# Four transformer layers on eight cores: each GpSimd weight split of the MLPs as two instructions of 512 columns

## What was changed

The subtraction of a piece, one instruction over its 1,024 columns, becomes two over 512 columns each, one behind the other. The first signals an event of its own that nobody waits for; the second signals the event that the one before did. The pieces, their place in the plan and the work of every other engine stay as they are.

```diff
                     pieces = weight_pieces(s)
                     a_, b_ = pieces[k[0]]
                     gp.wait_ge(scalar.sem, scalar.at(("weights high", name, a_)))
-                    gp.tensor_tensor(wL[:, a_:b_], wM[:, a_:b_], wH[:, a_:b_].bitcast(F32), ALU.subtract) \
+                    mid = (a_ + b_) // 2
+                    gp.tensor_tensor(wL[:, a_:mid], wM[:, a_:mid], wH[:, a_:mid].bitcast(F32), ALU.subtract) \
+                        .then_inc(pool.sem, pool.mark(("weights half low", name, a_)))
+                    gp.tensor_tensor(wL[:, mid:b_], wM[:, mid:b_], wH[:, mid:b_].bitcast(F32), ALU.subtract) \
                         .then_inc(pool.sem, pool.mark(("weights split", name) if k[0] == len(pieces) - 1 else
                                                       ("weights low", name, a_)))
```

## What the kernel has to compute

```python
def _swiglu(h, w_m1, b_m1, w_m2, b_m2):        # layer 0, HID = 1024
    u = h @ w_m1 + b_m1
    a, b = (u[..., :HID], u[..., HID:])
    return jax.nn.silu(a) * b @ w_m2 + b_m2
...
h = jax.nn.gelu(x_norm2 @ W_mlp1 + b_mlp1)     # layers 2 and 3, MLP = 1024
h = h @ W_mlp2 + b_mlp2
x = x + gate_m[:, None] * h
```

## Where the time went without the edit

| what | value |
| --- | --- |
| time | 424.4 us (423.28 to 425.3) |
| the profiled execution | 424.73 us, span of its slowest core (core 6) 422.7 us |
| TensorE busy | 387.1 us (92%) |
| VectorE busy | 277.7 us (66%) |
| ScalarE busy | 240.3 us (57%) |
| GpSimd busy | 138.8 us (33%), 186 instructions |
| weight splits on GpSimd | 14, 33.2 us |
| splits that start at 52.44, 110.96, 191.10, 343.24 us | 2.35, 2.34, 2.38, 2.35 us |
| two `kc` products of VectorE from 343.86 us | 2.07 us |
| 36 norm instructions `ht` of VectorE, shortest / median / longest | 381 / 412 / 2501 ns |

### Its profile

The page is one execution under the profiler, slowest core; times in us unless marked ns, Lnnn a source line. Parts: engine busy times, 40 slices in busy tenths (PEclk is TensorE's granted clock), DMA queues, the critical chain, the costliest instruction groups (busy, mean ns, idle before and its releaser), DMA issues. The chain is left out here.

```text
span 422.7 us, 9107 instructions; the slowest of 8 cores (412.8 to 422.7 us)
## 1 busy us (share of the span) xinstructions
PE 387.1 (92%) x3251; PEld 305.2 (72%) x3251; DVE 277.7 (66%) x929; ACT 240.3 (57%) x524; POOL 138.8 (33%) x186
## 2 busy tenths in 40 slices
PE   7999988878799999897999999899999989998896
PEld 6976757666698999686764455687998755446786
DVE  2335529899959797475499994657886596214464
ACT  1299965276355345486447777647633756662551
POOL 6201665685780422775000001033304142002030
PEclk9799989899999999999899999999999995599999
DMA  6994800300000300502100000030302300000000
GB/s 191 321 340 168 287 17 0 126 2 1 2 2 0 126 2 13 199 2 88 38 2 2 4 3 2 2 126 2 126 2 88 125 1 3 3 0 2 2 0 26
DMA packets 8880, 25.85 MB, mean 61 GB/s; under 512 B 930, under 2 KB 4484, under 8 KB 7556
## 3 DMA queue, kind: packets, MB, share of 16 engines
q1 hardware_dynamic: 8836, 25.27, 18.0%
HBM read 24.90 MB, written 0.26 MB: 60 GB/s over the span
## 5 line engine op out<-in xcount | busy, mean ns | idle before, releaser
L1885 DVE TENSOR_REDUCE nm<-pad 128x1 f32<-128x512 f32 x96 | 59.7, 682 | 6.7 <-PE pad L2234 6.5
L1925 PE MATMUL pad<-ident 128*128 128x128 f32 x360 | 58.8, 300 | 3.9 <-POOL ident L1335 1.7
L1400 POOL TENSOR_SCALAR rstd<-mv 128x1 f32<-128x1 f32 x36 | 8.6, 239 | 159.2 <-DVE mv L1728 157.9
L1633 ACT ACTIVATE pr<-pad 128x512 f32<-128x512 f32 x96 | 51.0, 597 | 13.9 <-PE pad L2256 11.3
L1925 PEld LDWEIGHTS pad<-ident 128*128 128x128 f32 x360 | 50.8, 207 | 10.6 <-issue 2.7
L1463 POOL TENSOR_TENSOR wL<-wM,wH 128x1024 fp32r<-128x1024 f32 x14 | 33.2, 2369 | 29.1 <-ACT wH L1611 29.1
L1831 DVE TENSOR_REDUCE mx<-pad 128x8 f32<-128x512 f32 (+1 forms) x36 | 23.6, 683 | 21.4 <-PE pad L2041 11.4
L1993 PE MATMUL pad<-hT,wA 128*128 128x256 f32 (+1 forms) x152 | 35.7, 384 | 1.7 <-ACT hT L1478 1.5
L2273 PE MATMUL pad<-pr,vp 128*32 128x256 f32 x384 | 33.5, 440 | 0.0
L1993 PEld LDWEIGHTS pad<-hT,wA 128*128 128x128 f32 x152 | 27.7, 197 | 6.4 <-ACT hT L1478 2.1
L1478 ACT ACTIVATE hT<-pad,modT 128x256 f32<-128x256 f32 (+1 forms) x32 | 16.0, 554 | 27.1 <-PE pad L1971 18.7
(11 more groups left out here) (154 smaller groups left out, 900.4 us busy)
## 6 DMA issues: line engine op xcount, KB each, us to landing
mod_late<-in_modulations SPq DMA_DIRECT2D x4, 1024.0 KB, 17.3
wM<-in_L_xcond_w_m SPq DMA_DIRECT2D x1, 2048.0 KB, 16.4
wM<-in_L_xcond_W_mlp SPq DMA_DIRECT2D x2, 1024.0 KB, 8.0
wM<-in_L_xcond_fc_w SPq DMA_DIRECT2D x2, 1024.0 KB, 7.9
mod_early<-in_modulations SPq DMA_DIRECT2D x1, 1792.0 KB, 12.5
wM<-in_L_xcond_w_m SPq DMA_DIRECT2D x1, 1024.0 KB, 18.1
wA<-in_L_xcond_w_qkv SPq DMA_DIRECT2D x1, 768.0 KB, 8.5
wA<-in_L_xcond_W_qkv SPq DMA_DIRECT2D x1, 768.0 KB, 4.3
```

The source lines that it names most:

```text
L1633: act.activation(pr[:, pr_slot[who], :], whole(bank_of[who]), ACT.Exp, scale=SCALE) \
L1885: dve.tensor_reduce(nm[:, n % 2, r, m:m + 1], whole(bank_of[what, si, u, g, r, m]), AX.X, ALU.max, negate=True).then_inc(vector.sem, vecto ...
L1925: mm(whole(bank)[:, 0:P], ident[:, :], ident[:, :], start=True, stop=True)
```

## On the chip

Faster: a run takes 1.2% less time than it did.

The kernel after takes 419.4 us (418.0 to 420.9, 4 runs) against 424.6 us (423.28 to 425.3, 4 runs): ratio 0.9882, 95% interval 0.9839 to 0.9924. It is faster by 5.2 us, about twice the 2.4 us that were forecast. The profiled execution took 419.71 us, its slowest core (core 2) 417.7 us.

A forecast was written before the change was run, and what follows sets the result against it. TensorE, 92% busy, was taken to bound the kernel, so only its waits behind held VectorE work count. 424.4 us less 2.8 saved plus 0.4 cost gave 422.0 us, range 419.6 to 424.6.

The forecast's parts named there:

- The mechanism: At three places a VectorE norm waits for the whole running GpSimd split; halving the instruction lets VectorE in between.
- Two places: At 52.51 and 191.82 us one held VectorE instruction is released some 1.1 us earlier, saving 1.1 and 0.9 us.
- the pair at 111 us: Two normalisations at 110.94 us: first gets in at the gap, second likely caught by the second half; 0.4 of 2.46 us saved.
- the pair of key products at 343 us: Two products of the fourth place, at 343.86 us, counted as a pair too: 0.4 us saved.
- the cost: GpSimd takes 0.19 us more per split, 2.7 us in all; 0.4 us of it counted on the chain.
- The rival: GpSimd issues its second half without giving VectorE its turn, nothing is released earlier: 425.5 us; slower was given 0.07.

## Afterwards

### Why the forecast was right in kind and had half the gain

**Main cause.** Three of the 14 weight splits of GpSimd run just when VectorE has a norm to do whose result TensorE waits for, and VectorE stands still until the GpSimd instruction under way has ended. Halved, the instruction ends 1.1 us earlier. With only these three halved, the median span of the cores at a mean granted clock over 0.94 is 413.6 us, as with all 14 (413.5, on another chip), from 418.6; with the other eleven halved it stays at 419.0. TensorE's idle time before the three places fell from 5.15 to 1.55 us on core 6, 3.6 us. The rest of the gain is clock: TensorE did the same instructions in 1.7 us less (mean of eight cores), since its granted clock fell to half speed less often.

**The mechanism was right.** The prediction took it that a norm is held by the running GpSimd instruction and gets in at the gap. The norm of 256 columns took 2.44, 1.36 and 0.81 us behind splits of 1,024, 512 and 256 columns, and 0.41 us where GpSimd started after it. The Trainium skill, page "SBUF — State Buffer", section "SBUF: two separate sides", says that VectorE and GpSimd share a pair of ports under an exclusive lock. Of a GpSimd instruction and a VectorE one of certain kinds, among them those with two inputs in SBUF (the on-chip memory), the one that starts first holds the pair for its whole instruction, and the other is blocked. The trace agrees for the key products, which have two such inputs: 0.28 us alone, 1.87 beside a split. The norms, with one such input, were held as well. Not every VectorE instruction is held. Additions with one input from TensorE's results took their usual 0.42 us beside a split, and the statistics of a norm's rows their usual 0.41.

**Two places as forecast.** 1.1 us at 52.5 us and 0.9 us near 190 us were predicted; TensorE's idle time there fell by 1.05 and 1.06 us.

**Mis-sized: the pair at 111 us.** The prediction counted 0.4 us of 2.46, since the second norm would be caught by the second half. 1.49 us were saved. The two norms took 0.40 and 1.36 us on seven of eight cores: the first is no longer caught, as it was before (2.50 and 0.40), and the second waits for the first half. By the records of core 6 the first norm starts 0.02 us ahead of the split before (110.94 us) and 0.06 us ahead of it after (107.02 us). GpSimd's timeline, kernel before:

```profile
110.96 2.34 POOL L1463 TENSOR_TENSOR wL<-wM,wH 128x1024 fp32r<-128x1024 f32 x1
```

and kernel after, where the first half takes 1.45 us, as if it were the one held:

```profile
107.08 1.45 POOL L1464 TENSOR_TENSOR wL<-wM,wH 128x512 fp32r<-128x512 f32 x1
```

Whether the first norm is caught depends on the splits further ahead. With three halved and the eleven others whole, both norms are caught on all cores (1.42 and 1.35 us) and TensorE waits 2.16 us, near the 2.06 us that the prediction left. With the eleven halved and this split whole the first is free on all cores. That the 0.2 us which each halved split adds to GpSimd turn the order is an inference; no run shifts GpSimd by itself.

**Wrong: the pair of key products at 343 us.** 0.4 us were counted and nothing came. One is held 0.79 us by the first half and the other 1.35 us by the second, where before it was 1.87 and 0.28. VectorE's timeline on core 6 has 2.07 us for the two in the kernel before,

```profile
343.86 2.07 DVE L1808 TENSOR_TENSOR kc<-kTc,row_mask 128x128 f32<-128x128 f32 x2
```

and the same in the kernel after:

```profile
337.68 2.07 DVE L1811 TENSOR_TENSOR kc<-kTc,row_mask 128x128 f32<-128x128 f32 x2
```

TensorE's wait behind them is 1.42 us before and 1.41 after.

**Mis-sized: the cost.** GpSimd's 0.2 us more per split was right (two times 1.28 for 2.37), but of the 0.4 us counted on the path little shows: TensorE's waits for GpSimd's top-k work went from 1.9 to 2.1 us on core 6.

**Left out: the clock.** The sum priced TensorE's waits and put what follows them at nothing, without a reason. On core 6 the granted clock fell to 0.50 at the 1.63 us wait, and behind it four transposes took 1.09 us in place of 0.63, four products 1.92 in place of 1.03: 1.35 us. Near the first two waits eight cores have 8 such falls before and 3 after, one of these at another wait. With the waits kept but filled with products of TensorE whose results are thrown away, none of the 8 was left, and the median span fell from 418.2 to 417.3 us (mean 418.0 to 416.5). In the kernel after TensorE's busy time is 1.7 us shorter in the mean of eight cores, with the same instructions.

The page "TensorE: Matmul & The Clock Gate" of the Trainium skill, section "HAM oscillation — how this bites in real kernels", describes a kernel whose clock falls at each wait for a transfer, and there the waits are longer than these. In this trace the clock fell at a wait of 1.6 us.

Not all falls follow the three waits. Near 200 us there are 5 falls before and none after, but 5 remain with the third wait filled, and 4 come with the third norm moved ahead of the split, so that TensorE has no wait there. Near 70 to 77 us, where no wait was shortened, there are 8 before and 4 after. In the other runs the kernels whose norms are held have 8 of 8 there with eleven splits halved, and 8 and 5 of 8 with the waits filled. Those whose norms are free have 3 of 6 with three splits halved, 4 of 8 with the norm first and 6 of 8 with quarters. That points to the change; how it acts there stays open, and with it the split of the 1.7 us.

**The rival** had GpSimd go into its second half ahead of VectorE, for 425.5 us. It never did: with the splits cut in quarters there are three gaps, and the norm took the first (0.81 us).

### What to carry to other kernels

Look in the trace for an instruction of VectorE whose longest duration is several times its median, and for a GpSimd instruction that ends with it: if TensorE waits behind it, cut that one GpSimd instruction, or let the short one go first if nothing behind the long one is needed soon. Cutting the others brought nothing here that could be measured (419.0 against 418.6 us) and costs GpSimd 0.2 us each. Two short instructions in a row can each be caught by a half and gain nothing, and a wait of TensorE is worth more than its length where the clock falls behind it.

### What the runs showed of the hardware that was not expected

- At the gap between two GpSimd instructions the waiting VectorE instruction goes next, even where GpSimd's second is ready: the norm ended 0.15 us after the first half, and the second half took 1.33 us where the first took 1.28.
- GpSimd's subtraction costs 2.37 us for 1,024 columns, 1.28 for 512 and 2.89 for four of 256, so a cut costs about 0.2 us.
- Which of two norms is caught hangs on some hundredths of a microsecond between two engines. It decides over 1.2 us of idle time of a third (0.97 against 2.16 us), and halved splits further ahead turn it.
- Beside a split VectorE's norms (0.41 us alone) lasted until the split's end (2.43 to 2.50 us, and 1.80 at the third place), and so did a key product (0.28 us alone, 1.87), while the statistics of the same rows (0.41 us) and additions to TensorE's results (0.42 us) took their usual time.
